# A fused LayerNorm, attention and FFN kernel: roots by a power on GpSimd, another order of loads and casts, another step plan for each head

**Trace summary.** One profiled execution on the slowest core, in us unless ns is written; L12 is line 12 of the kernel. 1 busy time (PEld: TensorE's weight loads), 2 busy tenths in 40 slices (PEclk: granted clock), 3 DMA queues, 4 the chain that ended last, 5 costly groups with the idle time before them and its releaser, 6 DMA issues.

```text
span 1669.5 us, 23252 instructions; the slowest of 8 cores (1663.9 to 1669.5 us)
## 1 busy us (share of the span) xinstructions
PE 1581.0 (95%) x8897; PEld 779.7 (47%) x9034; DVE 477.4 (29%) x1053; ACT 377.7 (23%) x508; POOL 65.9 (4%) x128
## 2 busy tenths in 40 slices
PE   3788999999998999999999999999999999999998
PEld 2544555555555544444444444444444444444444
DVE  5564455445445566111111111111111111111111
ACT  3453555555556311100000000000000000000000
POOL 0000000000000000000000000000000000000000
PEclk9899999999999999999999999999999999999999
DMA  9624325112143772535365646564444091939210
GB/s 301 173 72 77 61 51 96 20 30 33 20 68 65 114 214 89 101 31 45 33 56 47 53 37 54 49 52 38 38 39 38 1 109 55 98 79 106 79 52 29
DMA packets 33099, 117.15 MB, mean 70 GB/s; under 512 B 3744, under 2 KB 6112, under 8 KB 28128
## 3 DMA queue, kind: packets, MB, share of 16 engines
q0 software_dynamic: 17856, 58.73, 35.1%
q1 hardware_dynamic: 15136, 56.93, 10.5%
HBM read 233.08 MB, written 16.78 MB: 150 GB/s over the span
## 4 chain that ended last, share of the span: by engine, by line
PE 89%; DVE 4%; DMA 3%; issue 2%; ACT 1%; SPq 0%; DVEq 0%; ACTq 0%
PE PS L1083 20%; PE PS L1063 20%; PE PS L1069 20%; PE PS L890 7%; PE PS L1045 6%; PE PS L975 3%; PE PS L899 3%; PE PS L909 3%; PE PS L854 3%; PE PS L953 3%; DMA X<-xq 2%; PE PS L835 1%; DMA RES<-xq 1%; PE PS L934 1%; DVE ONa L600 1%
## 5 line engine op out<-in xcount | busy, mean ns | idle before, releaser
L1063 PE MATMUL PS<-X2T,W 128*128 128x512 bf16 x1506 | 344.9, 379 | 2.7 <-DVE RES L644 1.1
L1069 PE MATMUL PS<-X2T,W 128*128 128x512 bf16 x1505 | 344.9, 379 | 1.6
L696 DVE SCALAR_TENSOR_TENSOR FUSE<-PS,CF,SIL 128x512 bf16<-128x512 f32 x96 | 72.1, 751 | 589.8 <-PE PS L1069 581.3
L1063 PEld LDWEIGHTS PS<-X2T,W 128*128 128x128 fp8e4 x1536 | 150.1, 98 | 182.3 <-issue 1.5
L1069 PEld LDWEIGHTS PS<-X2T,W 128*128 128x128 fp8e4 x1536 | 150.3, 98 | 181.2
L771 ACT ACTIVATE P<-PS,NEGB 128x1024 bf16<-128x1024 f32 x192 | 172.3, 900 | 139.6 <-PE PS L953 137.0
L820 ACT ACTIVATE SIL<-PS,CF 128x512 bf16<-128x512 f32 x96 | 65.9, 687 | 584.7 <-PE PS L1063 584.7
L1083 PE MATMUL PS<-WDa,FUSE 128*128 128x512 fp8e4 x768 | 166.1, 379 | 1.2 <-DVE FUSE L696 1.2
L1083 PE MATMUL PS<-WDb,FUSE 128*128 128x512 fp8e4 x768 | 166.1, 379 | 0.0
L890 PE MATMUL PS<-XQT,WQ 128*128 128x512 bf16 x500 | 131.2, 379 | 0.9
L1083 PEld LDWEIGHTS PS<-WDa,FUSE 128*128 128x128 bf16 x768 | 75.0, 98 | 92.1 <-issue 1.7
(11 more groups left out here) (128 smaller groups left out, 1058.0 us busy)
## 6 DMA issues: line engine op xcount, KB each, us to landing
W<-gu POOLq DMA_DIRECT2D x48, 512.0 KB, 9.5
X<-xq SPq DMA_DIRECT2D x8, 1024.0 KB, 10.3
X<-xo SPq DMA_DIRECT2D x8, 1024.0 KB, 5.5
WQ<-wq POOLq DMA_DIRECT2D x16, 512.0 KB, 6.6
WO<-wo POOLq DMA_DIRECT2D x16, 512.0 KB, 10.0
RES<-xq SPq DMA_DIRECT2D x8, 1024.0 KB, 13.9
res_scr<-RES SPq DMA_DIRECT2D x8, 1024.0 KB, 5.5
RB<-res_scr SPq DMA_DIRECT2D x32, 256.0 KB, 4.4
```

The costliest lines, as they stand in the source:

```text
L696: e.scalar_tensor_tensor(FUSE[:, io * 1024 + qb * 512:io * 1024 + qb * 512 + 512], bank(2 * (f % 3) + 1), USC[:, io:io + 1], SIL[f % 3][:, ...
L1063: mm = e.matmul(bank(2 * (f % 3)), W8[io % 4][:, c * 128:(c + 1) * 128], X2T[:, c * 1024 + qb * 512:c * 1024 + qb * 512 + 512], start=(c = ...
L1069: mm = e.matmul(bank(2 * (f % 3) + 1), W8[io % 4][:, 2048 + c * 128:2048 + (c + 1) * 128], X2T[:, c * 1024 + qb * 512:c * 1024 + qb * 512 ...
```

**Starting point.**

- time, median of 3: 1670.07 us (1669.6 to 1670.41)
- profiled execution: its time: 1671.04 us
- its span (slowest core): 1669.5 us (all cores 1663.9 to 1669.5)
- TensorE busy: 1581.0 us (95%)
- VectorE busy: 477.4 us (29%)
- ScalarE busy: 377.7 us (23%)
- GpSimd busy: 65.9 us (4%)
- chain that ended last: TensorE 89%, VectorE 4%, DMA 3%, issue 2%, ScalarE 1%

**Computes.**

```
def layer(x):                        # x: (4, 2048, 2048), float32
    x = x + attention(layernorm(x))  # layernorm: (x - mean) / sqrt(var + 1e-5)
    x = x + ffn(layernorm(x))

attention(x):                        # 16 heads of 128, latent of 512
    lat = rmsnorm(x @ wkv_a.T)       # eps 1e-6
    k, v = split(lat @ wkv_b.T)      # 16 heads each
    q = x @ wq.T + wq_b
    # the upper 64 columns of q and k of a head are turned by freqs
    # (one pair per head: freqs[:16] is broadcast over the heads)
    o = softmax(causal(q k.T / sqrt(128))) v
    return o @ out_w.T + out_b

ffn(x):                              # 2048 -> 6144 -> 2048, weights as float8
    fuse = silu((x @ gate) * gate_scale) * ((x @ up) * up_scale)
    return (fuse @ down) * down_scale
```

**Change tried.**

- The root of the LayerNorm over the input becomes `(var + eps) ** -0.5` on GpSimd, in two operations of one column, in place of a square root on ScalarE and a reciprocal on VectorE. Each tile has its own column for mean, variance and root. For tiles 0 to 4 the statistics of the next tile are no longer taken before a tile is normalised. GpSimd's first weight loads stand behind the roots of tiles 0 to 6, the second behind those of 7 to 15.
- The loads of X1 and of the third weight strip come earlier; ScalarE casts the strips in another order; the rope matmul stands before a latent product instead of two products later, and VectorE takes its result one tile later.
- In each head the 16 products of a query half stand together. The jobs are in other steps and banks. Of the values, three of four tiles are evicted by ScalarE (in group 0 the first 8, as before).

```diff
+STEPS_V = ["K0:7", "q16", "O1:7", "K1:6 K2:7", "V0:6 K3:7", "q16 O0:7", "", "N:7", "X:6 V1:7",
+           "Y:6", "V2:7", "V3:6"]                       # heads 0 to 11, job:bank
+STEPS_N = ["K0:7 q1 q4", "q7 K1:7", "q1 q3 K2:7", "", "K3:7", "q8 q8", "O1:7", "N:6", "X:7", "",
+           "Y:6 O0:7", ""]                              # heads 12 to 14
-A_SPLIT = [5, 5, 6, 5, 5, 6]      # query products in steps 0 to 5, around K0..K3 in steps 0 to 3;
-                                  # O1 in 4, O0 first in 5, V in 6, 7, 9, 11, N 7, X 8, Y 9
+V_ON_ACT = (0, 1, 2)
+def value_on_act(g, tt):
+    return tt < 8 if g == 0 else tt % 4 in V_ON_ACT
...
 sync_prog
         load_x(0)
         e.dma_start(out=CB[:, :], ...)
+        load_x(1)
         e.dma_start(out=CF[:, :], ...)
...
-        load_x(1)
         load_wkva(0)
         load_x(2)
         load_wkva(1)
         load_x(3)
+        load_wkva(2)
         load_x(4)
-        load_wkva(2)
-        load_x(5)
         load_wkva(3)
...
 gpsimd_prog
+        def rstd(n):
+            e.wait_ge(v_var, n + 1)
+            e.tensor_tensor(VE[:, n:n + 1], MV[:, 2 * n + 1:2 * n + 2], EPSC[:, 0:1], Op.add).then_inc(g_ve, 1)
+            e.wait_ge(g_ve, n + 1)
+            e.tensor_tensor(RSTD[:, n:n + 1], VE[:, n:n + 1], HALF[:, 0:1], Op.pow).then_inc(g_rstd, 1)
...
             if h == 0:
-                e.wait_ge(v_xh, 5)
+                for n in range(7):
+                    rstd(n)
             elif h == 1:
+                for n in range(7, 16):
+                    rstd(n)
                 e.wait_ge(t_lat, 12)
...
 vector_prog
         def normalise(n):
-            e.wait_ge(s_sd, n + 1)
-            e.wait_ge(v_var, n + 1)
-            chain(e.reciprocal(RSTD[:, n % 8:n % 8 + 1], SD[n % 2][:, 0:1]))
+            e.wait_ge(g_rstd, n + 1)
...
-        stats(0)
         for n in range(16):
-            if n < 15:
+            if n < 6:
+                stats(n)
+            if 5 <= n < 15:
                 stats(n + 1)
             normalise(n)
-            if n == 3:
+            if n == 1:      # squares of the rope factors
...
-            if n == 5:
+            if n == 6:      # takes the rope matmul's result
...
 scalar_prog
-        sqrt_var(0)
-        for n in range(6):
-            tile(n)                       # sqrt_var(n + 1), transposed(n)
-            if n in (0, 1, 3, 4):
-                cast((0, 1, 3, 4).index(n))
+        e.wait_ge(v_eps, 1)
+        e.activation(SDL[:, 0:1], EPSC[:, 0:1], AFT.Sqrt)
+        for n in range(2):
+            transposed(n)
+            cast(n)
+        for n in range(2, 4):
+            cast(n)
+            transposed(n)
+        transposed(4)
+        transposed(5)
...
 tensor_prog
         lat(0, 0, 0, 256)
         lat(0, 1, 0, 256)
         transposes(2, XH[2])
+        lat(0, 2, 0, 256)
         transposes(3, XH[3])
-        lat(0, 2, 0, 256)
-        transposes(4, XH[0])
-        lat(0, 3, 0, 256)
-        lat(0, 0, 256, 512)
         e.wait_ge(v_c2, 1)
         e.matmul(bank(5, 0, 16), M2s[0:64, :], C2Q[0:64, 0:16], ...)
+        lat(0, 3, 0, 256)
+        transposes(4, XH[0])
+        lat(0, 0, 256, 512)
         transposes(5, XH[1])
```

More of the change, by code:

```diff
@@ L19, with values_taken @@
 VW = 130
-A_SPLIT = [5, 5, 6, 5, 5, 6]
+STEPS_V = [
+    "K0:7",
+    "q16",
+    "O1:7",
+    "K1:6 K2:7",
+    "V0:6 K3:7",
+    "q16 O0:7",
+    "",
+    "N:7",
+    "X:6 V1:7",
+    "Y:6",
+    "V2:7",
+    "V3:6",
+]
+STEPS_N = [
+    "K0:7 q1 q4",
+    "q7 K1:7",
+    "q1 q3 K2:7",
+    "",
+    "K3:7",
+    "q8 q8",
+    "O1:7",
+    "N:6",
+    "X:7",
+    "",
+    "Y:6 O0:7",
+    "",
+]
+V_ON_ACT = (0, 1, 2)
+DVE_ORDER = ("evict", "mask", "heads")
+def value_on_act(g, tt):
+    return tt < 8 if g == 0 else tt % 4 in V_ON_ACT
+def values_taken(g, tt):
+    mine = value_on_act(g, tt)
+    return sum(1 for k in range(16 * g + tt + 1) if value_on_act(k // 16, k % 16) == mine)
 def head_plan(h):
@@ L30, in head_plan, with put @@
     ends = [[] for _ in range(12)]
-    def put(s, job, lo=0, n=None):
-        n = UNITS[job[0]] if n is None else n
-        steps[s].append((job, lo, n))
+    def put(s, job, b, lo, n):
+        steps[s].append((job, b, lo, n))
         if lo + n == UNITS[job[0]]:
             ends[s].append(job)
[L38 to L62, removed]
+    n = h + 1
@@ new lines, in head_plan @@
+    at = 0
+    for s, line in enumerate((STEPS_V if h < 12 else STEPS_N) if h < 15 else []):
+        for word in line.split():
+            if word[0] == "q":
+                left = int(word[1:])
+                while left:
+                    now = min(left, 16 - at % 16)
+                    put(s, ("Q", n, at // 16), 6, at % 16, now)
+                    at += now
+                    left -= now
+                continue
+            kind, b = word.split(":")
+            if kind == "O1":
+                job = ("O", h - 1, 1)
+            elif kind == "O0":
+                job = ("O", h, 0)
+            elif kind[0] == "K":
+                job = ("K", n, int(kind[1:]))
+            elif kind[0] == "V":
+                job = ("V", h // 4 + 1, 4 * (h % 4) + int(kind[1:]))
+            else:
+                job = (kind, n)
+            if kind != "O1" or h > 0:
+                put(s, job, int(b), 0, UNITS[kind[0]])
@@ L63, in head_plan @@
     if h == 15:
+        put(4, ("O", 14, 1), 7, 0, 4)
+        put(5, ("O", 15, 0), 7, 0, 4)
         for s, d, lo, n in ([(s, 0, 2 * s, 2) for s in range(6)] + [(s, 1, 3 * s - 18, 3) for s in range(6, 10)]
                             + [(10, 0, 12, 4), (11, 1, 12, 4)]):
-            put(s, ("P", 0, d), lo, n)
+            put(s, ("P", 0, d), 6 + d, lo, n)
     return steps, ends
@@ L149, in build_nc @@
     o_cb = take(1024)
-    o_small = take(2560)
+    o_small = take(2816)
     XQT = at("XQT", 16384, BF16, o_xqt)
@@ L208, in build_nc @@
     BNS = [small("BNSa", 24), small("BNSb", 24)]
-    MV = [small(f"MV{i}", 2) for i in range(4)]
-    SD = [small("SDa", 1), small("SDb", 1)]
-    RSTD = small("RSTD", 8)
+    MV = small("MV", 48)
+    SD = small("SD", 24)
+    RSTD = small("RSTD", 24)
+    VE = small("VE", 16)
+    HALF = small("HALF", 1)
     NM = small("NM", 2)
@@ L253, in build_nc @@
     v_xh = sem("v_xh")
+    v_eps = sem("v_eps")
     v_diag = sem("v_diag")
@@ L269, in build_nc @@
     s_sd = sem("s_sd")
+    g_rstd = sem("g_rstd")
+    g_ve = sem("g_ve")
     s_t = sem("s_t")
@@ L306, in build_nc @@
         for st in PLAN[h][0]:
-            order += [(job, 6 + job[2] % 2 if job[0] == "P" else 6 if job[0] in "QNXY" else 7)
-                      for job, lo, _ in st if lo == 0]
+            order += [(job, b) for job, b, lo, _ in st if lo == 0]
     order += [(("P", 0, 2), 6), (("P", 0, 3), 7), (("O", 15, 1), 6)]
@@ L321, in evicted @@
         if job[0] == "V":
-            return (s_v, job[2] + 1) if job[1] == 0 and job[2] < 8 else (v_v, count(job) - 8)
+            return (s_v if value_on_act(job[1], job[2]) else v_v), values_taken(job[1], job[2])
         return EVICTED[job[0]], count(job)
@@ L389, in sync_prog @@
         load_x(3)
+        load_wkva(2)
         load_x(4)
-        load_wkva(2)
-        load_x(5)
         load_wkva(3)
-        for n in range(6, 16):
+        for n in range(5, 16):
             load_x(n)
@@ L507, in stats @@
             chain(ins)
-            e.bn_aggr(MV[n % 4][:, 0:2], BNS[n % 2][:, 0:24]).then_inc(v_var, 1)
+            e.bn_aggr(MV[:, 2 * n:2 * n + 2], BNS[n % 2][:, 0:24]).then_inc(v_var, 1)
         def normalise(n):
-            e.wait_ge(s_sd, n + 1)
-            e.wait_ge(v_var, n + 1)
-            chain(e.reciprocal(RSTD[:, n % 8:n % 8 + 1], SD[n % 2][:, 0:1]))
+            e.wait_ge(g_rstd, n + 1)
             if n >= 4:
                 e.wait_ge(t_t, count(("T", n - 4, 1)))
-            e.tensor_scalar(XH[n % 4][:, :], X[n % 4][:, :], MV[n % 4][:, 0:1], RSTD[:, n % 8:n % 8 + 1],
+            e.tensor_scalar(XH[n % 4][:, :], X[n % 4][:, :], MV[:, 2 * n:2 * n + 1], RSTD[:, n:n + 1],
                             Op.subtract, Op.mult).then_inc(v_xh, 1)
@@ L554, in evict @@
                 _, g, tt = job
-                if g == 0 and tt < 8:
+                if value_on_act(g, tt):
                     return
@@ L604, in vector_prog @@
         e.memset(EPSC[:, 0:1], 1.0e-5)
-        e.memset(EPSC[:, 1:2], 1.0e-6)
+        e.memset(HALF[:, 0:1], -0.5)
+        e.memset(EPSC[:, 1:2], 1.0e-6).then_inc(v_eps, 1)
         chain(e.memset(ONEF[:, :], 1.0))
-        stats(0)
         for n in range(16):
-            if n < 15:
+            if n < 6:
+                stats(n)
+            if 5 <= n < 15:
                 stats(n + 1)
             normalise(n)
-            if n == 3:
+            if n == 1:
                 e.wait_ge(d_const, 48)
@@ L648, in add @@
                 chain(ins)
-                e.bn_aggr(MV[t % 4][:, 0:2], BNS[t % 2][:, 0:24]).then_inc(v_var, 1)
```

(54 more changed lines are left out.)

**After the run.** The kernel now needs 2.4% less time.

| | before | after |
|---|---|---|
| time, median | 1669.84 us | 1630.13 us |
| ratio, after to before | | 0.9762, 95% interval 0.9742 to 0.9781 |
| span of the profiled execution | 1669.5 us | 1628.2 us |
| TensorE busy | 1581.0 us (95%) | 1573.4 us (97%) |
| first exponential, mean of the 8 cores | 160.7 us | 148.1 us |

The kernel is 39.7 us faster. Some executions of every kernel are slower on one die or both, whose cores then show a lower granted clock (1705.76 us in one of four of the changed kernel), and they are left out of the ratios. The first and the last exponential mark the head loop off, and they place the gain. The start is 12.6 us shorter (160.7 - 148.1). The loop is 26.8 us shorter (390.9 against 364.1). Behind the loop nothing moved: on the slowest core 1115.3 us followed the last exponential's start before (1669.5 - 554.2), and 1115.1 us after (1628.2 - 513.1).

A forecast was written before the change was run, and what follows sets the result against it. TensorE was taken to set the time where the change acts, losing it at the start and in the head loop. The sum was 1670 - 8 (start) - 11 (head loop, net) = 1651 us, range 1639 to 1662.

The forecast's parts named there:

- the transposes behind the divisions: Head loop: 16 query products placed before the transposes cover TensorE's 11.8 us wait for VectorE's divisions; 11 us of gain.
- the other waits: Head loop: waits before value products (4.3 us) and the tiny norm matmul (2.7 us); 4 us gained of 7 us.
- 4 us of new waits on exponentials: Head loop: in steps now nearly empty, new waits for exponentials take 4 us off the gain.
- ScalarE's room for more evictions: Head loop: ScalarE, busy 55 of 100 us, has room for three more value evictions per head; no separate size.
- the statistics at 41.20 us: Start: VectorE takes tile 4's statistics before normalising tile 3; the change removes this order; no separate size.
- Start, 8 us: Start: 8 us of gain, counted from 9.3 us of TensorE idling in the 42 us from 42 to 84 us.
- slow products: Start, 42 to 84 us: part of TensorE's loss is slow products at granted clock 0.81; no separate size.
- The other two waits that the prediction named: Start: TensorE waits 3.53 us for the last cast, VectorE 10.02 us for the rope matmul; the change removes both.
- The way to slower: Start and loop: GpSimd trips cost 8 us, loop waits move to exponentials; 1678 us; chance of slower by over 0.2%: 0.08.

**Why the prediction was wrong.**

The kernel was forecast at 1651 us, with 1639 to 1662, from 8 us of gain at the start and 11 in the head loop. It took 1630.13 us. The direction and both places were right, and most of the waits that it named did go. Both sizes were too small, and one wait at the start was misread. Below, the start ends and the loop begins with the first exponential, and the loop ends with the last one, each as a mean of the 8 cores.

**What made the kernel faster.** Two thirds of the 39.7 us come from the plan of the head loop. With the old plan put back into the changed kernel it took 1658.63 us, and the loop grew from 364.1 us to 391.3, the length it had before (390.9). TensorE is the engine that sets the time. In the kernel before it waited 28.6 us in the loop on the slowest core (26.6 us as a mean of the cores), mostly for VectorE; with the new plan it waits 4.5 us (4.6) and is busy 99.05 of 100 us. Another 12.6 us come from the start.

**Head loop, the transposes behind the divisions: right.** The wait of 11.8 us was counted as 11 us of gain. With nothing but these transposes moved behind the queries in the old kernel, the loop shrank by 11.0 us and the time by 11.2 us.

**Head loop, the other waits: mis-sized, the failing term.** The prediction gave 4 us, a part of 7 us of other waits, and took 4 us off again for new waits, so nothing net beyond the transposes. It was a part of too small a sum. It left out the 3.4 us that value products waited for value evictions and the 2.9 us before attention times values. All of the other waits came to some 17 us (28.6 - 11.8; 15 us as a mean of the cores), and most of them went, since only 4.5 us of any kind is left. What the loop gained beyond the transposes is 15.8 us (26.8 - 11.0). Not all of it is waits: TensorE's idle time in the loop fell by 22.8 us, and its busy time, for no fewer products, by 4.1 us (362.9 to 358.8), a term that the prediction does not have. With the old plan put back the busy time was 362.9 us again, so it is the plan's; what in the plan makes it was not tested.

**Head loop, 4 us of new waits on exponentials: did not happen.** They were a guess without a row. In the trace the waits for exponentials are 1.7 us, 1.1 us more than before. The scores of a step are made a step ahead and ScalarE, busy 55 of 100 us before and 66 after, kept up even in steps with no other work.

**ScalarE's room for more evictions: true and without effect.** With the value evictions back on VectorE the changed kernel took 1630.97 us, and its waits were nearly the same (5.0 us as a mean of the cores, against 4.6). The place of a job among its neighbours mattered here, not the engine that evicts it.

**Start, a wait misread.** The prediction took the statistics at 41.20 us for those of tile 4, ahead of the normalisation of tile 3, and said that the change takes this order out. By the order of the normalisations in the trace they are those of tile 6, ahead of tile 5. There the change keeps the order, and tile 5 is normalised at 44.18 us against 44.28: this wait gained nothing. Tiles 0 to 4, where the order did change, come 1.6 to 6.3 us earlier. In the changed kernel this head start is gone at tile 5, where VectorE waits 0.5 us for the load and then takes the statistics of two tiles.

**Start, 8 us: the idle time was near, the slow products had no price.** The start became 12.6 us shorter. The prediction named idle time and slow products as the two parts of the loss, but priced only the first. TensorE's idle time ahead of the first exponential fell by 8.1 us (44.1 to 36.0) and its busy time by 4.4 us (116.6 to 112.2), of which some 1 us is query products that moved into the loop. That the 8 us agree is in part luck: they were taken from the 9.3 us of idling from 42 to 84 us, and there idling only fell to 8.7 us (from 9.0 to 7.9 us as a mean of the cores). What changed there is the clock. On the slowest core the granted clock was 0.81 before, 0.88 with the old order of the start put back, and 0.96 after; as a mean of the cores 0.85, 0.90 and 0.96.

**Start, which edits carry it.** The other two waits that the prediction named, for the last cast and for the rope matmul, are links of one chain: VectorE waits for a small matmul, which stands behind products, which wait for the last cast, which waits for its load. With the old order of the loads and later casts alone, the kernel took 1633.27 us, and the first exponential was 3.1 us later. With the casts, the products and the rope matmul in their old order as well, it took 1637.46 us, the first exponential was 6.5 us later, and VectorE waited 5.04 us for the rope matmul again. So this chain is worth 6.5 of the 12.6 us, and what that run keeps, the roots on GpSimd, the earlier load of one tile and the order of the statistics, is worth the other 6.1 us. Of these only the root was undone by itself, with the new chain in place. The prediction mentioned it without a price: with the roots back on ScalarE and VectorE the kernel took 1635.70 us, and the first exponential came at 152.4 us and not 148.1, since a root then queues behind evictions (VectorE waits 9.9 us for such roots over the start, against 5.8 us for those of GpSimd). If the two add, 1.8 us remain (6.1 - 4.3). They were not tested, and they are little more than the 1.3 us by which the first exponential of two kernels with the same start differed. The Trainium skill, "PSUM — Partial Sum Buffer", section "Engine vs sequencer instructions", calls the queues of ScalarE and VectorE strict FIFO. This trace agrees for VectorE: while it waited 10.02 us for the rope matmul, the statistics of tile 7 stood behind it and began at 56.28 us.

**The way to slower**, GpSimd trips of 0.5 us on VectorE's path for each of 16 tiles, did not come about. A trip costs more than that, 1.2 us, but only tiles 0 to 4 waited for one, 5.8 us in all. From tile 5 on the next tile's statistics cover the trip.

**What to carry to other kernels.**

When one engine sets the time and its waits are short and many, sum all of them, by what they wait for, over the whole loop. Here that sum was 26.6 us as a mean of the cores, and a better order removed 22.0 us of it and gained 26.8 us; picking out the largest wait and guessing a fraction of the rest gave 11 us, less than half. That the sum comes so near the gain is in part chance, since 4 us of the gain were busy time. To remove such a wait, let the waiting engine do other work between the instruction that feeds the producer and the one that needs its result. Here that was worth 11 us for two moved lines, while moving evictions to the idler engine was worth nothing.

In a start-up, follow a wait back over all engines before pricing it: a small matmul placed behind a late load held up another engine's next tile, and undoing only one link looked cheap (2 to 3 us) though the chain was worth 6.5 us. Price slow products as well as idle ones: where the granted clock is below 1, a better order gives back time in both.

**What the runs showed of the hardware.**

Of two kinds of VectorE instruction, one holds GpSimd up. The addition of one column, the first of the two root operations, takes 0.19 us when VectorE takes statistics or is idle, but 1.16 us when it starts while VectorE normalises a tile. From the timelines of the kernel after:

```profile
41.42 2.47 DVE L563 BATCH_NORM_STATS2 BNSa<-X 128x6 f32<-128x512 f32 x4
41.42 0.19 POOL L492 TENSOR_TENSOR VE<-MV,EPSC 128x1 f32<-128x1 f32 x1 [5.00 <-DVE MV L565]
41.76 0.55 POOL L494 TENSOR_TENSOR RSTD<-VE,HALF 128x1 f32<-128x1 f32 x1
...
44.18 1.34 DVE L571 TENSOR_SCALAR XH<-X,MV,RSTD 128x2048 bf16<-128x2048 f32 x1
44.40 1.16 POOL L492 TENSOR_TENSOR VE<-MV,EPSC 128x1 f32<-128x1 f32 x1 [2.09 <-DVE MV L565]
```

The second addition starts 0.22 us into the normalisation and ends with it (45.52 and 45.56). The Trainium skill, "SBUF — State Buffer", section "SBUF: two separate sides", describes the port pair that the two engines share as "an exclusive lock, not a bandwidth split"; the stretch to the end of the other engine's instruction agrees with it. It cost nothing here, as the root had 2.5 us of statistics to hide behind. The power itself took 0.55 us for one column, and the whole trip from the end of the aggregation to the start of the normalisation 1.2 us where nothing covered it.

The recorded granted clock does not tell TensorE's rate early in the span. From 28.21 us of the kernel before 32 products of 256 columns took 6.43 us at a recorded clock of 1.00; as many such products took 6.33 us at 0.56 from 48.89 us, and 3.66 us at 1.00 from 50.94 us of the kernel after.
